# Stage A of a transformer layer: transposing three of four tiles by DMA, and another order of the first transfers

### What does this kernel compute?

```python
x = x + _layernorm(_L0_attn_ref(_layernorm(x), Wq, Wk, Wv, Wo))
x = x + _layernorm(_L0_ffn_ref(_layernorm(x), ...))
# in _L0_attn_ref:
q = _rms_norm(q)                    # q, k, v are x @ W.T, by heads of 128
k = _rms_norm(k)
attn = softmax(einsum('bhqd,bhkd->bhqk', q, k) * scale)
y = einsum('bhqk,bhkd->bhqd', attn, v)
vn = v / max(norm(v), 1e-12)
y = y - sum(y * vn) * vn
```

### What does the change do?

From batch 2 on, three of a batch's four tiles (42 of the 64 in all) are transposed by a DMA from SBUF to SBUF, issued by SyncE; the fourth, and the core's own eight, go through TensorE as before. The transposed tiles lie in six places instead of four, each of 128 x 2048 elements. From tile 10 on x is loaded through GpSimd's queue. A batch's four value products come before its four key products. At the start, the two tables of constants are written on chip instead of loaded, the third tile of x waits for three quarters of the value weights, the key weights wait for the third tile of x, and each head's query weights wait for a further tile to be normalized.

```diff
-    xnT_sb = at(R0 + 57344, "xnT_sb", [128, NCB * 512], BF16)
+    xnT_sb = at(R0 + 57344, "xnT_sb", [128, 6 * D], BF16)
+    xnTs = xnT_sb[:, :].rearrange("p (s c q) -> p s c q", s=6, c=NCB)
+    place = lambda t: (0, 1, 2, 3, 4, 5, 2, 3)[t % 8]
+
+    DMA_T = [t for t in range(NMY, NALL) if t % 4 < 3]
+    PE_T = [t for t in range(NALL) if t not in DMA_T]
+    NDT = {t: i for i, t in enumerate(DMA_T)}
+    NPT = {t: i + 1 for i, t in enumerate(PE_T)}
+    pos = lambda t: t if t < NMY or t % 8 < 4 else t + (2 if t % 4 < 2 else -2)
...
     def sync(s):
 
-        for t in range(NALL):
...
+        def x_turn(t):
+            if t >= NALL:
+                return
+            s.wait_ge(xn_done, t + 1)
+            if t >= NMY + 4:
+
+                s.wait_ge(kq_done, JOB["k", t // 4 - (1 if t % 4 >= 2 else 2), NKV - 1] + 1)
+            s.dma_start_transpose(out=xnTs[:, place(t), :, :], in_=xn[t % 2][:, :]).then_inc(xT_in[NDT[t] % 3], 16)
+
+        for t in range(10):
+            if t >= 2:
+                s.wait_ge(xn_done, t - 1)
+            if t == 2:
+                s.wait_ge(wv_in[2], 16)
+            s.dma_start(out=xa[t % 2][:, :], in_=x_my[t * 128:(t + 1) * 128, :]).then_inc(x_in[t % 2], 16)
+        x_turn(8)
+        x_turn(9)
+        s.wait_ge(ssq_free, FREED["vn", NMY - 1])
+        s.dma_start(out=cat(vnd, 2 * NKV), in_=vnT_own).then_inc(vn_stored, 16)
+        for b in range(2, NB):
+            t = 4 * b
+            if b != 4:
+                x_turn(t + 2)
+            x_turn(t + 4)
+            x_turn(t + 5)
+            if b == 3:
+                x_turn(t + 6)
...
     def gpsimd(g):
         for c in range(4):
             g.dma_start(out=cat(wv_sb[:, c * 4 * KV:(c + 1) * 4 * KV], 4), in_=rows(wvT)[:, 4 * c:4 * c + 4, :]).then_inc(wv_in[c], 16)
+        g.wait_ge(x_in[0], 32)
         for j in range(NKV):
-            g.dma_start(out=wk_sb[:, j * D:(j + 1) * D], in_=wk_r[j]).then_inc(wk_in, 16)
-        for h in range(NH):
-            g.dma_start(out=wqb(h), in_=wq_r[h]).then_inc(wq_in[h // 4], 16)
+            g.dma_start(out=wk_sb[:, j * D:(j + 1) * D], in_=wk_r[j]).then_inc(wk_in[j], 16)
+
+        for t in range(5, NALL):
+            if t >= 10:
+                g.wait_ge(xn_done, t - 1)
+                g.dma_start(out=xa[t % 2][:, :], in_=x_my[t * 128:(t + 1) * 128, :]).then_inc(xg_in[t % 2], 16)
+            h = t - 5
+            if h < NH:
+                g.wait_ge(xn_done, min(t - 1, 17))
+                g.dma_start(out=wqb(h), in_=wq_r[h]).then_inc(wq_in[h // 4], 16)
...
     def tensor(te):
...
+            if t in NDT:
+                te.wait_ge(xT_in[NDT[t] % 3], 16 * (NDT[t] // 3 + 1))
...
-                    x = xown(cb)[:, b * 512:(b + 1) * 512] if b < 2 else xnT_sb[:, cb * 512:(cb + 1) * 512]
-                mm = te.matmul(kq_ps[i % 3][:, :], w, x, start=(cb == 0), stop=(cb == NCB - 1))
+                    x = xown(cb)[:, b * 512:(b + 1) * 512] if b < 2 else xnTs[:, 2 * (b % 2):2 * (b % 2) + 4, cb, :]
+                out_ = kq_ps[i % 3][:, :] if kind == "q" or b < 2 else cat(kq_ps[i % 3][:, :], 4)
+                mm = te.matmul(out_, w, x, start=(cb == 0), stop=(cb == NCB - 1))
...
         for b in range(NB):
             t = 4 * b
             i = JOB["k", b, 0]
-            x_transposes(t + 1)
+            if b < 2:
+                x_transposes(t + 1)
             v_mm(t)
...
             v_mm(t + 2)
             if b < 2:
                 vn_transposes(t + 1)
+            v_mm(t + 3)
+            if b < 2:
+                vn_transposes(t + 2)
             job(i)
             if b < 2:
-                vn_transposes(t + 2)
-            x_transposes(t + 4)
-            for k in range(1, NKV):
-                job(i + k)
-                squares_sum(i + k - 1)
-            v_mm(t + 3)
-            squares_sum(i + NKV - 1)
+                vn_transposes(t + 3)
+            job(i + 1)
+            squares_sum(i)
+            if b == 0:
+                x_transposes(4)
+            job(i + 2)
+            squares_sum(i + 1)
+            job(i + 3)
+            squares_sum(i + 2)
```

More of the change, by code:

```diff
@@ L1 @@
+import math
 import numpy as np
@@ L69, in build @@
     eye = nc.dram_tensor("eye", [128, 128], BF16, kind="ExternalInput").ap()
-    ones = nc.dram_tensor("ones", [128, 128], BF16, kind="ExternalInput").ap()
-    consts = nc.dram_tensor("consts", [128, 8], F32, kind="ExternalInput").ap()
     out = nc.dram_tensor("out", [TPC, D], F32, kind="ExternalOutput").ap()
@@ L114, in build @@
     xn = [at(R0 + 49152 + 4096 * i, f"xn{i}", [128, D], BF16) for i in range(2)]
-    xnT_sb = at(R0 + 57344, "xnT_sb", [128, NCB * 512], BF16)
-    sq_sb = [at(R0 + 73728 + 1024 * i, f"sq_sb{i}", [128, 512], BF16) for i in range(2)]
-    qst = [at(R0 + 75776 + 1024 * i, f"qst{i}", [128, 512], BF16) for i in range(2)]
-    rr_sb = at(R0 + 77824, "rr_sb", [128, 512], F32)
+    xnT_sb = at(R0 + 57344, "xnT_sb", [128, 6 * D], BF16)
[6 more added lines that the diff above has]
+    pos = lambda t: t if t < NMY or t % 8 < 4 else t + (2 if t % 4 < 2 else -2)
+    sq_sb = [at(R0 + 81920 + 1024 * i, f"sq_sb{i}", [128, 512], BF16) for i in range(2)]
+    qst = [at(R0 + 83968 + 1024 * i, f"qst{i}", [128, 512], BF16) for i in range(2)]
+    rr_sb = at(R0 + 86016, "rr_sb", [128, 512], F32)
     KV_sb = at(KV0, "KV_sb", [128, NKV * 2 * NT], BF16)
@@ L205, in build @@
     ops = [opb[i] for i in (6, 7, 2, 3, 0, 1, 4, 5)]
-    consts_in = sem("consts_in")
+    eye_in, ebias_in, consts_set = sem("eye_in"), sem("ebias_in"), sem("consts_set")
     x_in = [sem(f"x_in{i}") for i in range(2)]
-    wv_in, wk_in = [sem(f"wv_in{i}") for i in range(4)], sem("wk_in")
+    wv_in, wk_in = [sem(f"wv_in{i}") for i in range(4)], [sem(f"wk_in{i}") for i in range(NKV)]
     wq_in = [sem(f"wq_in{i}") for i in range(4)]
@@ L213, in build @@
     xtr_done, xnT_done = sem("xtr_done"), sem("xnT_done")
+    xT_in, xg_in = [sem(f"xT_in{i}") for i in range(3)], [sem(f"xg_in{i}") for i in range(2)]
     v_done, vev_done = sem("v_done"), sem("vev_done")
@@ L258, in build @@
     for b in range(NB):
-        if 1 <= b <= 2:
-            USES.append(("vn", 4 * b - 1))
+        if b >= 1:
+            USES.append(("job", JOB["k", b, 0] - 1))
         if b < 2:
-            USES += [("vn", 4 * b + k) for k in range(3)]
-        USES += [("job", JOB["k", b, j]) for j in range(NKV)]
+            USES += [("vn", 4 * b + k) for k in range(4)]
+        USES += [("job", JOB["k", b, j]) for j in range(NKV - 1)]
         if b == 3:
-            USES += [("job", Q0 + k) for k in range(2 * NH)]
+            USES += [("job", Q0 - 1 + k) for k in range(2 * NH)]
+    USES.append(("job", len(JOBS) - 1))
     FREED = {k: i + 1 for i, k in enumerate(USES)}
@@ L313, in sync @@
                                 in_=qst[k % 2][:, :]).then_inc(q_stored[k % 2], 16)
-            if t >= 2:
-                s.wait_ge(xn_done, t - 1)
-            s.dma_start(out=xa[t % 2][:, :], in_=x_my[t * 128:(t + 1) * 128, :]).then_inc(x_in[t % 2], 16)
         for k in range(2):
@@ L428, in x_stats @@
             st = lnA[t % 4]
-            v.wait_ge(x_in[t % 2], 16 * (t // 2 + 1))
+            if t < 10:
+                v.wait_ge(x_in[t % 2], 16 * (t // 2 + 1))
+            else:
+                v.wait_ge(xg_in[t % 2], 16 * ((t - 10) // 2 + 1))
             for k in range(4):
@@ L439, in xT_out @@
                 return
-            b, k = divmod(t, 4)
             for r in range(2):
[L442 to L445, removed]
-                    continue
[L447 to L451, removed]
+                v.wait_ge(xtr_done, 2 * (NPT[t] - 1) + r + 1)
+                if t >= NMY:
+                    if t >= NMY + 4:
+                        v.wait_ge(kq_done, JOB["k", t // 4 - 1, NKV - 1] + 1)
+                    v.tensor_copy(xnTs[:, place(t), 8 * r:8 * r + 8, :], cat(tp_ps[r][:, :], 8)).then_inc(xnT_done, 1)
+                    continue
+                v.tensor_copy(KVp[:, 2 * r:2 * r + 2, 2048:6144].rearrange("p k (c q) -> p k c q", c=4)[:, :, :, t * 128:(t + 1) * 128],
+                              tp_ps[r][:, :].rearrange("p (k c q) -> p k c q", k=2, c=4)).then_inc(xnT_done, 1)
         def scale(i):
@@ L477, in vnT_out @@
             v.tensor_copy(dst, cat(vnT_ps, NKV)).then_inc(ssq_free, 1)
-        v.wait_ge(consts_in, 64)
+        v.memset(consts_sb[:, :], 0.0).then_inc(dve_seq, dv.up())
+        v.wait_ge(dve_seq, dv.n)
+        v.memset(consts_sb[:, C_EPS_LN:C_EPS_LN + 1], 1e-5)
+        v.memset(consts_sb[:, C_EPS_RMS:C_EPS_RMS + 1], RMS_EPS)
+        v.memset(consts_sb[:, C_QBIAS:C_QBIAS + 1], -0.5 * math.log(128.0))
+        v.memset(consts_sb[:, C_VNEPS:C_VNEPS + 1], 1e-24)
+        v.memset(ones_sb[:, :], 1.0).then_inc(consts_set, 1)
         x_stats(0)
@@ L486, in vector @@
             t = 4 * b
[L487 to L493, removed]
+            i = JOB["k", b, 0]
             if b < 2:
+                xT_out(t + 1)
+                if b == 1:
```

(158 more changed lines are left out.)

### What does the profiler show before the change?

The page is one execution under the profiler, slowest core; times in us unless marked ns, Lnnn a source line. Parts: engine busy times, 40 slices in busy tenths (PEclk is TensorE's granted clock), DMA queues, the critical chain, the costliest instruction groups (busy, mean ns, idle before and its releaser), DMA issues.

```text
span 2875.1 us, 40084 instructions; the slowest of 8 cores (2858.9 to 2875.1 us)
## 1 busy us (share of the span) xinstructions
PE 2750.9 (96%) x14202; PEld 1220.1 (42%) x14202; DVE 1262.7 (44%) x1689; ACT 1461.1 (51%) x1550; POOL 100.3 (3%) x167
## 2 busy tenths in 40 slices
PE   2799999999999999969999999999999999999998
PEld 1344445554333333323333333544444444444443
DVE  3451355554577776746777676540000000000015
ACT  3454566655899999968999996330000000000011
POOL 1000000000000000000000000001000000011100
PEclk8999999999999999989999999999999999999999
DMA  9640233332000111171012102645433443339535
GB/s 207 150 143 32 72 120 130 129 136 78 23 16 13 16 13 13 13 118 23 13 16 56 16 10 29 175 103 103 73 64 69 73 74 65 68 75 141 78 51 190
DMA packets 100287, 214.68 MB, mean 75 GB/s; under 512 B 35368, under 2 KB 64552, under 8 KB 88560
## 3 DMA queue, kind: packets, MB, share of 16 engines
q0 software_dynamic: 50080, 91.91, 20.0%
q1 hardware_dynamic: 49440, 120.14, 14.0%
q10 hardware_dynamic: 576, 0.07, 0.0%
HBM read 281.65 MB, written 22.35 MB: 106 GB/s over the span
## 4 chain that ended last, share of the span: by engine, by line
PE 89%; DMA 4%; DVE 2%; ACT 2%; issue 2%; ACTq 0%; DVEq 0%; POOL 0%; SPq 0%; POOLq 0%
PE S_ps L1021 15%; PE yT_ps L978 15%; PE opb L1146 10%; PE gu L1117 10%; PE gu L1129 10%; PE kq_ps L924 10%; PE v_ps L897 7%; PE cps L1085 3%; PE dn_ps L996 3%; PE tp_ps L880 2%; DMA rdn_sb<-rdd 1%; DMA xa<-x_my 1%; PE ssq_ps L931 1%; DMA dred_sb<-dnd 1%; PE gu L1133 1%
## 5 line engine op out<-in xcount | busy, mean ns | idle before, releaser
L794 ACT ACTIVATE P_sb<-S_ps 128x1536 bf16<-128x1536 f32 (+1 forms) x683 | 937.2, 1460 | 101.6 <-PE S_ps L1021 76.3
L1021 PE MATMUL S_ps<-qth,KV_sb 128*128 128x512 bf16 x2048 | 555.6, 380 | 10.7 <-ACT P_sb L794 8.0
L978 PE MATMUL yT_ps<-P_sb,KV_sb 128*128 128x512 bf16 x2048 | 554.8, 380 | 0.2
L566 DVE TENSOR_TENSOR pacc_sb<-P_sb,pacc_sb 128x1536 f32<-128x1536 bf16 x256 | 449.9, 1757 | 101.3 <-ACT P_sb L794 86.1
L851 ACT ACTIVATE hid<-gu 128x512 bf16<-128x512 f32 x86 | 51.4, 597 | 574.5 <-PE gu L1134 574.5
L1117 PE MATMUL gu<-xn2T,wg_sb 128*128 128x512 bf16 x1376 | 313.7, 381 | 4.0 <-DMA wu_sb<-wu_r 4.0
L659 DVE TENSOR_TENSOR hid<-hid,gu 128x512 bf16<-128x512 bf16 x86 | 59.1, 688 | 580.7 <-ACT hid L851 580.7
L1129 PE MATMUL gu<-xn2T,wu_sb 128*128 128x512 bf16 x1376 | 311.0, 379 | 0.0
L978 PEld LDWEIGHTS yT_ps<-P_sb,KV_sb 128*128 128x128 bf16 x2048 | 200.2, 98 | 244.5 <-issue 3.9
L1146 PE MATMUL opb<-wdq_sb,hid 128*128 128x512 bf16 x1376 | 302.4, 379 | 0.0
L1021 PEld LDWEIGHTS S_ps<-qth,KV_sb 128*128 128x128 bf16 x2048 | 166.8, 97 | 315.4 <-issue 192.0
(11 more groups left out here) (117 smaller groups left out, 2016.2 us busy)
## 6 DMA issues: line engine op xcount, KB each, us to landing
xa<-x_my SPq DMA_DIRECT2D x72, 1024.0 KB, 5.5
wg_sb<-wg_r POOLq DMA_DIRECT2D x43, 512.0 KB, 5.2
wu_sb<-wu_r POOLq DMA_DIRECT2D x43, 512.0 KB, 7.3
wdq_sb<-wd POOLq DMA_DIRECT2D x40, 512.0 KB, 8.9
KV_sb<-wq_r POOLq DMA_DIRECT2D x16, 512.0 KB, 74.2
rdn_sb<-rdd SPq DMA_DIRECT2D x32, 256.0 KB, 5.7
wo_sb<-woT POOLq DMA_DIRECT2D x4, 2048.0 KB, 39.7
out<-xa SPq DMA_DIRECT2D x8, 1024.0 KB, 5.3
```

The source lines that it names most:

```text
L566: v.tensor_tensor(pacc_sb[:, :], P[:, :], pacc_sb[:, :], ALU.add).then_inc(pacc_done, 1)
L794: a.activation(P_sb[X % 8][:, 0:n], S_ps[X % 2][:, 0:n], AF.Exp).then_inc(e_done, 1)
L978: mm = te.matmul(yT_ps[:, :], KVh[:, u // (2 * NKV), NT + kt * 128:NT + (kt + 1) * 128], P_sb[X % 8][:, (T % 3) * 512:(T % 3 + 1) * 512], ...
L1021: mm = te.matmul(S_ps[i % 2][:, (T % 3) * 512:(T % 3 + 1) * 512], KVh[:, h // NKV, kt * 128:(kt + 1) * 128], qth[h % 2][:, qb * 512:(qb + ...
```

### How fast was the old version?

| | |
|---|---|
| time, median of 3 runs | 2877.34 us |
| time of the profiled execution | 2876.65 us |
| its span on the slowest core | 2875.1 us |
| TensorE busy | 2750.9 us (96%) |
| ScalarE busy | 1461.1 us (51%) |
| VectorE busy | 1262.7 us (44%) |
| stage A | from the start to about 740 us |

### What was expected?

The prediction took TensorE to bound steady stage A and full DMA engines the first 100 us. 2877 - 44 (transposes) - 25 (start) = 2808 us, plus a few us for new gaps, gave 2812 us, range 2780 to 2860.

### What happened to the run time?

Change in run time: +7.6%.

The time goes up by 7.6%: the ratio to the kernel before is 1.0759, with a 95% interval of 1.0679 to 1.0838. The executions compared took 3093.6 to 3106.2 us.

What follows compares the result with a forecast made beforehand.

Steps and rivals of the forecast that it cites:

- a batch's DMA work as a sum: Stage A: four loads of about 3.1 us leave some 17 us of a 29 us batch for three transposes, 5.6 us each.
- The strongest way to the other side: Stage A: a transpose holds the engines 10 us, batches become DMA-bound at 42 us, about 2990 us; chance of slower 0.12.
- TensorE's 44 us: Steady stage A: transposes of 42 tiles leave TensorE at 1.06 us each, all on the path, saving 44 us.
- such new gaps: Stage A: new gaps between loads and transposes, allowed a few us, taking the forecast from 2808 to 2812 us.
- The start: First 150 us: holding query weights back brings x earlier, recovering 25 us of TensorE's 66.5 us idle.

### Why was the prediction wrong?

The change was forecast to save 65 us and to end at 2812 us; it cost about 220 us (7.6%).

**The main cause is that x's loads, issued by GpSimd's software queue, and the DMA transposes slow each other down while both are in flight.** With only the issuer of the 54 loads changed, from GpSimd to ScalarE's hardware queue, the kernel took 2921 to 2944 us instead of 3094 to 3106, so the pair accounts for 150 to 185 us of the loss. With the transposes put back on TensorE the same exchange moved the time by only 0.4 points (2940 to 2944 us with GpSimd, 2945 to 2949 with ScalarE). The mechanism shows in the price of a packet (its time on one of the sixteen DMA engines, from which the price of a whole transfer follows; packets can overlap): a transpose's packet took 59 ns of an engine beside GpSimd's loads and 25 ns beside ScalarE's, and a load 5.1 us of all sixteen engines beside transposes and 3.1 us from the same software queue without them. A window of the changed kernel's core 7 shows a part of one wait (us; busy us of TensorE, its weight loads, VectorE, ScalarE and GpSimd; granted clock, DMA share, GB/s):

```profile
520.00:529.00 9.00, 0.00 (x0) 0.00 (x0) 1.16 (x4) 4.52 (x7) 0.54 (x1) 0.50 1.33 68
```

From 520 to 529 us the DMA engines' packets overlap to a share of 1.33 while only 68 GB/s move, and TensorE does nothing. With ScalarE's loads beside a transpose a share of 1.08 moved 245 GB/s, so it is not that the two no longer overlap there. The prices above are those of core 7; how much the pair slows differs by core (59 to 63 ns a packet on cores 1, 3, 5 and 7, 37 to 46 ns on cores 0, 2, 4 and 6), and the slowest core sets the time.

**How that reaches TensorE.** The one wait of TensorE that the changed kernel's trace lists between 400 and 900 us (core 7; us in total, times, longest), then its chain of waits from 500 to 700 us (start, us, what; xa is a loaded tile, bst its statistics, KV_sb a scaled key product, ssq_ps a sum of squares, kq_ps a key and v_ps a value product):

```profile
PE ssq_ps L1011 <- DVE KV_sb L504: 175.5, 10, 22.1
```

```profile
by line: DMA xa<-x_my 48.1%; PE v_ps L976 20.1%; PE kq_ps L1004 11.2%; DVE bst L473 5.0%; ACT xn L771 4.2%; issue 3.1%; PE ssq_ps L1011 2.0%; PE tp_ps L957 1.8%; DVE KV_sb L504 1.4%; ACT lnA L765 0.6%; ACT lnA L749 0.6%; DVE lnA L475 0.5%;
...
556.04 24.55 DMA xa<-x_my
580.69 2.48 DVE bst L473 x4
583.74 0.70 DVE KV_sb L504
584.57 0.59 PE ssq_ps L1011
585.16 5.95 PE kq_ps L1004 x16
591.33 3.45 PE v_ps L976 x16
```

A load issued at 556.0 us lands 24.6 us later. VectorE must take that tile's statistics before it scales a finished key product, the scaling frees PSUM, and TensorE's next sum of squares waits for it, with the next key product behind it in TensorE's order; 48.1% of the chain is waiting for such loads. TensorE waits so once a batch, 17.6 us on average, which is about what a batch takes more: 50 us instead of 33. The wait costs once more behind it: while TensorE is idle (520 to 529 us above) its granted clock is at 0.50, the lower of its two levels (1.2 GHz), and the key product behind the wait shown takes 5.95 us, where a value product of as many matmuls takes 3.45 at full clock. Between 500 and 700 us four such key products took 5.1 to 6.0 us, so this is 1.7 to 2.5 us a batch.

**The step that failed: a batch's DMA work as a sum.** The forecast took 3.1 us for each of four loads, left 17 us of the batch's 29 for three transposes, and concluded that they fit if one takes no more than 5.6 us. With a hardware queue for the loads a transpose did take 3.2 us, so it would have fitted. But the price of a load measured without transposes did not hold beside them: together they came to about 4 x 5.1 us of loads and 3 x 7.7 us of transposes, 43.5 us (7.7 us is 2080 packets of 59 ns over sixteen engines). The load's price, measured alone, was added to the transposes' as if the two were independent.

**The strongest way to the other side** was given as a transpose that holds the engines for 10 us, a batch of 42 us and 2990 us. The direction and the place were right, the reason was not: it is the pair that is slow, and a batch took 50 us, more than the 43.5 us that its packets' times add up to.

**TensorE's 44 us were not on the path any more.** The forecast subtracted 1.06 us of TensorE's time for each of 42 tiles, because TensorE was the limit. With hardware-queue loads the DMA time no longer doubles, and the kernel is still 1.8% slower than before: TensorE was busy 88.8 us of 100 at 500 to 600 us, so the time taken from it did not come back. There the chain waits 37.9% of its time for a transpose to land, 11.7 to 14.4 us a time, because ScalarE must not overwrite a normalized tile until its transpose has landed; the forecast had put a few us in all at such new gaps. Even with all transposes back on TensorE and only the rest of the change kept (values ahead of keys, the new start, six places), the kernel took 2940 to 2949 us, whichever queue did the loading. So the reordered stage A costs some 60 to 75 us of its own, as run here with the transposes' places chosen anew. With GpSimd loading, the trace of that kernel names the wait: TensorE waits 3.6 us a batch for VectorE's copy out of PSUM, which stands in VectorE's order behind the statistics of a tile still being loaded, and the key product behind it takes 4.84 us instead of 3.45. The two together are about what its batches take more than before (37.6 us against 33); that is read from the trace, not shown by a run. What the order would cost with DMA transposes but without their waits stays open: on top of ScalarE's loads, moving two normalizations and their statistics behind the roots and scalings took the DMA off the path and brought nothing (2943 us, one execution).

**The start** was counted at 25 us, from holding the query weights back. Tile 8's value products came 16 us earlier (131.8 us instead of 148.0), and TensorE's idle time in the first 100 us fell from 54.6 to 40.6 us. So the direction was right and the size was 14 to 16 us; no run tells which of the changes at the start brought it, and the next batches used it up.

The Trainium skill, in "Advanced Engine Details and Errata", section "X-Bar Transpose (TRN2)", says that transpose DMAs are as fast as regular ones on this chip. The trace does not agree: with hardware-queue loads a transpose of 0.52 MB took 3.2 us of all engines, where a load of 1.05 MB took 38.1% of 200 us over 23.0, 3.3 us, so about twice the price by the byte.

### What carries over to other kernels?

The price of a DMA is measured beside the transfers that will be in flight with it, not alone: here two kinds of some 3 us each cost 5.1 and 7.7 us together. When DMA transposes go into a kernel, try the bulk loads beside them on a hardware queue (here that brought back 150 to 185 us) and look at ns per packet of each queue in the trace. An engine that was the limit is the limit only as long as the order around it keeps it fed; an in-order engine that takes the next tile's statistics before it frees a finished product passes every late load on.

### What did the runs show of the hardware?

- Software-queue loads and DMA transposes in flight together: a transpose's packet takes 59 ns instead of 25, a load 5.1 us of sixteen engines instead of 3.1 (core 7; the 25 ns on core 5 with ScalarE's loads). With one tile of four transposed by DMA, five transposes in 200 us brought the loads to 5.3 us from 400 to 600 us and to 4.0 us from 500 to 700. With only a quarter of the bytes loaded a transpose takes 3.6 us. Why the two disturb each other, no run here shows.
- The disturbance differs by core: from 400 to 600 us a transpose's packet takes 59 to 63 ns and a load 5.1 to 5.6 us on cores 1, 3, 5 and 7, 37 to 46 ns and 4.3 to 4.8 us on cores 0, 2, 4 and 6. With ScalarE's loads it is 21 to 26 ns and 3.3 to 3.6 us on all eight.
- Without transposes beside it the software queue is no slower than SyncE's hardware queue: 3.1 us a load and 5.2 us to landing, against 3.0 and 5.2.
- A DMA transpose of 128 x 2048 two-byte elements takes 2080 packets, 3.2 us of all engines beside hardware-queue loads, and lands after 7.8 us.
